# Later K gathers for the first sequence, and one exponential ahead of an output cast, in an eight-core layer stack

## The chip, the cores and the metric

The kernel runs on all 8 cores of one Trainium2 chip, each core working on 4 of the 32 batch entries. The metric is the device time in microseconds of the slowest core. Before the change it is 201.48 us, the median of 3 runs (200.87 to 201.54).

## The reference, cut to what matters

`x` (32 x 32 x 512, float32) goes through four residual layers. Layers 0 to 2 are small: a LoRA pair chosen per batch entry, a full 512x512 weight chosen per entry ("expert"), and a shared weight with a chosen low-rank part. Layer 3 is attention over a paged cache and takes nearly all the time:

```python
q = rope(rmsnorm(x @ Wq.T))            # 32 heads of 128
k = rope(rmsnorm(x @ Wk.T)); v = x @ Wv.T   # 8 heads of 128
kc = k_cache[block_table].reshape(bsz, 512, 8, 128)     # 16 pages of 32 keys
vc = v_cache[block_table].reshape(bsz, 512, 8, 128)
k_all, v_all = concat([kc, k]), concat([vc, v])         # 544 keys
scores = where(valid, einsum('bqhd,bkhd->bhqk', q, k_all) * SCALE, -1e30)
o = einsum('bhqk,bkhd->bqhd', softmax(scores), v_all)
x = x + o.reshape(bsz, seqlen, 4096) @ Wo.T
```

## The kernel before, in words

Each core holds 4 sequences of 32 tokens, 128 tokens in all. The order of all work is written out by hand, engine by engine, with semaphores between the engines.

**Projections.** The weights of layer 3 come as blocks of 1,024 KB. Blocks 0 and 1 are Wk, 2 and 3 Wv, 4 to 11 Wq, 12 to 19 Wo. SyncE's queue loads them in order (L320): blocks 0 to 3 into `w_in`, 4 to 7 into `w_more` once layer 1 is done (`l1_done`), 8 to 11 into `w_in` again as blocks 0 to 3 have been used (L315). `project(m)` on TensorE (L917) waits for block m and multiplies it with the tokens; `turn_qk` transposes the normed and rotated heads (L953) between the projections. VectorE rotates and scales (L697, L727), GpSimd adds the rotated halves from the fourth Q or K block on (L279, L280).

**K of sequence 0.** The cached keys are gathered by GpSimd's indirect DMA (L341). For sequence 0 the gather is cut in two halves, `h` 0 and 1, of the same size (`k_pairs`), each held back until a weight block has landed (L381 to L384). Its reader is `turn_k(0)` (L956, L1053, the transpose of L972), which waits for both halves and stands on TensorE ahead of `project(10)`. Behind the two gathers GpSimd's own order waits for the low part of the new keys (`kn_lo_done`, L385), places new keys for units 0 and 1, and then adds halves for the Q blocks.

**Attention.** A unit is one sequence with one K head (8 per sequence, 32 in all). For unit s: TensorE transposes K (`turn_k`, L972); ScalarE casts it to `k_hi` (L498) and VectorE takes the rest, `k_lo` (L790); TensorE computes scores in six matmuls (`scores`, L975); VectorE masks and reduces (`reduce`, L749); ScalarE takes the exponential (`exponentials`, L505); VectorE normalises (`normalise`, L759 to L766); TensorE transposes the result (`turn_p`, L999), ScalarE copies it (`copy_pt`, L514) and TensorE multiplies it with V (`values`). After each fourth unit the outputs of the group are complete (`group_done`); ScalarE casts them to the high part (`o_high`, L526) and VectorE takes the low part (`o_low`, L772).

**The round around the change.** `scores(s)` waits for `k_lo` of unit s and for `reduce(s-1)`, which frees the score banks. `k_hi` has two buffers. In round 6 the engines' orders are:

- TensorE: `scores(6)`, `turn_qk(9)`, `turn_p(4)`, `values(3)` and the new values of group 0, `turn_k(8)`; then round 7: `scores(7)`, `turn_k(9)`, `turn_p(5)`, `values(4)`; then `scores(8)`.
- ScalarE: `split_k_high(7)`, `store_qk(9)`, `copy_pt(4)`, `o_high(0)`, `exponentials(6)`; then `split_k_high(8)`, `split_k_high(9)`, `exponentials(7)`, `copy_pt(5)`.
- VectorE: `reduce(6)`, `split_k_low(7)`, `split_q_low(9)`, `normalise(5)`, `o_low(0)`; then `split_k_low(8)`, `reduce(7)`, `split_k_low(9)`, `normalise(6)`.

In the later rounds (the loop from `DEEP` = 7 on) the cast of four outputs already stands last in its round on ScalarE.

Of the kernel before, what the change touches and what calls it, by code (L numbers as in the profile page):

```python
# [34 lines left out]
KB, VB, QB, OB = 2, 2, 8, 8  # L35
# [42 lines left out]
def build(nc, a, out):  # L78
    with ExitStack() as ctx:
# [143 lines left out]
        def chunk(c):  # L223
            return slice(512 * c, 512 * (c + 1))

        def seq(b):
            return slice(S * b, S * (b + 1))
# [14 lines left out]
        def block_ready(m):  # L242

            if WRING <= m < 2 * WRING:
                return more_ready[m - WRING], 16
            return w_ready[m % WRING], 16 * max(m // WRING, 1)
# [19 lines left out]
        def split_w_low(eng, ops, c, done):  # L266

            q, part = c // KC, c % KC
            if c < AHEAD:
                eng.wait_ge(w_hi_pool, c + 1)  # L270
            else:
                eng.wait_ge(w_hi_done, c - AHEAD + 1)
            ops.tensor_tensor(w_lo[:, q % 2, chunk(part)], w_in[:, (NPRO + q) % WRING, chunk(part)],  # L273
                              w_hi[:, q % 2, chunk(part)].bitcast(F32), ALU.subtract).then_inc(done, 1)

        def add_halves(ops, n):

            c4, s4 = heads(r_cos[:, n % 2]), heads(r_sin[:, n % 2])
            ops.tensor_tensor(c4[:, :, 0:HALF], c4[:, :, 0:HALF], s4[:, :, HALF:HD], ALU.add)  # L279
            ops.tensor_tensor(c4[:, :, HALF:HD], c4[:, :, HALF:HD], s4[:, :, 0:HALF], ALU.add).then_inc(summed, 1)  # L280
# [57 lines left out]
        @block.gpsimd  # L338
        def _(pool):
            def gather(dst, table, rows, done):  # L340
                pool.indirect_dma_start(dst, None, table, bass.IndirectOffsetOnAxis(rows, 0)).then_inc(done, 16)  # L341

            nc.gpsimd.iota(positions[:], pattern=[[1, VCH], [VCH, P]], base=0, channel_multiplier=0).then_inc(numbered, 1)
            pool.wait_ge(idx_ready, 1)

            for h, (kcs, table) in enumerate(((slice(0, KC - 1), "l1_w"), (slice(KC - 1, KC), "l1_w_last"))):
                for b in range(B):
                    gather(w_exp[:, b, kcs].rearrange("p k n -> p (k n)"), a[table], e_idx[:, b:b + 1], exp_in[h])
            nc.gpsimd.memset(v_new[:].rearrange("p b g u d -> p (b g u d)"), 0.0).then_inc(v_padded, 1)
            pool.wait_ge(idx_ready, 2)  # L350

            def gather_keys(b):
                gather(k_buf[b][:].rearrange("p c n -> p (c n)"), a["k_rows"], kv_idx[:, b:b + 1], k_in[b])

            def gather_values(b):
                gather(v_buf[b % 2][:].rearrange("p c n -> p (c n)"), a["v_rows"], kv_idx[:, b:b + 1], v_in[b])

            def split_high_ahead(c):

                q, part = c // KC, c % KC  # L360
                if c == 0:

                    pool.wait_ge(kt_done, HK)
                if part == 0:
                    pool.wait_ge(*block_ready(NPRO + q))
                nc.gpsimd.tensor_copy(w_hi[:, q % 2, chunk(part)], w_in[:, (NPRO + q) % WRING, chunk(part)]).then_inc(w_hi_pool, 1)

            def place_new_keys(s):

                b, k = s // HK, s % HK  # L370
                if s >= 2:

                    pool.wait_ge(s_done, s - 1)
                nc.gpsimd.tensor_copy(k_hi[:, s % 2, L:KEYS], kn_hi[:, k, seq(b)])
                nc.gpsimd.tensor_copy(k_lo[:, s % 2, L:KEYS], kn_lo[:, k, seq(b)]).then_inc(kn_placed, 1)


            pool.wait_ge(l1_done, 1)

            pool.wait_ge(idx_ready, 3)  # L380
            for h, m in enumerate((KB + VB, KB + VB + 2)):  # L381

                pool.wait_ge(*block_ready(m))
                gather(k_buf[0][:, 2 * h:2 * h + 2].rearrange("p c n -> p (c n)"), a["k_pairs"], k0_idx[:, h:h + 1], k_in[0])  # L384
            pool.wait_ge(kn_lo_done, KB)  # L385
            place_new_keys(0)
            place_new_keys(1)
            for n in range(4, KB + QB):
                pool.wait_ge(roped, n + 1)
                add_halves(nc.gpsimd, n)  # L390
                if n == 6:
                    gather_values(0)
                elif n == 7:

                    pool.wait_ge(proj_done, 2 * WRING)
                    gather_keys(1)
                elif n == 8:
                    place_new_keys(2)
                    place_new_keys(3)
            place_new_keys(4)  # L400
            gather_values(1)
            for s in range(5, UNITS):
                if HK + 5 <= s < HK + 5 + AHEAD:

                    pool.wait_ge(p_normed, s - 3)
                    split_high_ahead(s - HK - 5)
                elif s >= SPLIT_FROM:
                    if s == SPLIT_FROM:

                        pool.wait_ge(kt_done, SPLIT_FROM)  # L410
                    pool.wait_ge(p_normed, s - 3)
                    split_w_low(pool, nc.gpsimd, s - SPLIT_FROM, w_lo_pool)
                place_new_keys(s)
                if s == 6:
                    pool.wait_ge(rn_done, KB + QB)
                    gather_keys(2)
                elif s == HK + 4:

                    pool.wait_ge(pv_done, HK)
                    gather_values(2)  # L420
                elif s == 2 * HK - 1:

                    pool.wait_ge(kt_done, 2 * HK)
                    gather_keys(3)
                elif s == 2 * HK + 4:
                    pool.wait_ge(pv_done, 2 * HK)
                    gather_values(3)
            for c in range(AHEAD, OB * KC):
                if on_pool[c]:
                    split_w_low(pool, nc.gpsimd, c, w_lo_pool)  # L430

        @block.scalar
        def _(act):
# [48 lines left out]
            def store_qk(n):  # L482

                act.wait_ge(qk_turned, n + 1)
                if n < KB:
                    nc.scalar.copy(kn_hi[:, REP * n:REP * (n + 1)],
                                   ps[:, TURN[n]].rearrange("p (h t) -> p h t", h=REP)).then_inc(qk_stored, 1)
                else:
                    nc.scalar.copy(qo_hi[:, n - KB],
                                   ps[:, TURN[n]].rearrange("p (h t) -> p t h", h=REP)).then_inc(qk_stored, 1)  # L490

            def split_k_high(s):

                act.wait_ge(kt_done, s + 1)
                if s >= 2:

                    act.wait_ge(s_done, s - 1)
                nc.scalar.copy(k_hi[:, s % 2, 0:L], ps[:, KT_BANK[s]]).then_inc(k_hi_done, 1)  # L498

            def exponentials(s):  # L500
                act.wait_ge(max_done, s + 1)
                if s >= 2:

                    act.wait_ge(p_turned, s - 1)
                nc.scalar.activation(pr[:, s % 2, 0:KEYS], sm[:, s % 2], ACT.Exp,  # L505
                                     bias=sm_min[:, s % 2:s % 2 + 1], scale=-1.0,
                                     accum_out=row_sum[:, s % 2:s % 2 + 1]).then_inc(exp_done, 1)

            def copy_pt(s):

                act.wait_ge(p_turned, s + 1)
                if s >= 2:
                    act.wait_ge(pv_done, s - 1)
                nc.scalar.copy(pt[:, s % 2], ps[:, PT_A]).then_inc(pt_copied, 1)  # L514

            def copy_new(g):

                act.wait_ge(new_turned, g + 1)
                if g >= 2:
                    act.wait_ge(group_done, g - 1)  # L520
                nc.scalar.copy(pt_new[:, g % 2], ps[:, PT_B, 0:P]).then_inc(new_copied, 1)
# [43 lines left out]
            for s in range(3, DEEP):  # L565
                split_k_high(s + 1)
                if s == 3:
                    store_qk(8)
                elif s == 6:
                    store_qk(9)  # L570
                copy_pt(s - 2)
                if s - 2 == GROUP - 1:
                    copy_new(0)
                if s - 3 == GROUP - 1:
                    o_high(0)
                exponentials(s)
            split_k_high(DEEP + 1)
            for s in range(DEEP, UNITS + 3):
                if s + 2 < UNITS:
# [575 lines left out]
```

## Time and profile before

| what | value |
|---|---|
| time, median of 3 runs | 201.48 us |
| time of the profiled execution | 201.86 us |
| its span on the slowest core (core 5) | 200.1 us |
| TensorE busy | 179.1 us (90%) |
| VectorE busy | 129.9 us (65%) |
| ScalarE busy | 110.5 us (55%) |
| GpSimd busy | 58.9 us (29%) |
| granted TensorE clock, by core | 0.997 to 1.000 |
| DMA, mean over the span | 227 GB/s |

The profiled execution's own time is 1.8 us above its span: work around the first and the last instruction. The views used below are: spans by core; the chain that ended last; the instructions of one engine in order of time (start us, us busy, engine, line, what is written <- what is read, and in square brackets the idle time before it and what released it); the DMA queues in a stretch (q1 carries SyncE's loads, q0 GpSimd's gathers: packets, MB, share of the 16 engines' time); and the issues of DMAs (size, us from issue to landing). Matmul records overlap, and their ends are modelled.

### The profile page before, as it was taken

What the parts mean: (1) busy time and instruction counts of PE and PEld (TensorE: products, weight loads), DVE (VectorE), ACT (ScalarE), POOL (GpSimd) and SP (SyncE); (2) the same over time, 40 slices, a digit from 0 to 9 for tenths busy, and PEclk for the clock granted to TensorE, in tenths of its full rate; (3) what the DMA queues carried; (4) which work ended last, traced back from release to release, by engine and by line L of the source; (5) the groups of instructions that cost most, each with busy time, mean ns of one, the idle gap of its engine ahead of it and who ended that gap; (6) DMA issues with size and microseconds to landing.
All of it is one profiled execution on the core that took longest, in us unless ns stands there. A gap on an engine that the chain in (4) does not pass through costs nothing.

```text
span 200.1 us, 3409 instructions; the slowest of 8 cores (197.4 to 200.1 us)
## 1 busy us (share of the span) xinstructions
PE 179.1 (90%) x1132; PEld 147.1 (74%) x1132; DVE 129.9 (65%) x349; ACT 110.5 (55%) x291; POOL 58.9 (29%) x118
## 2 busy tenths in 40 slices
PE   2530989999998999899999999999999999999993
PEld 2430248444443456589989999999999999999993
DVE  2053024191399789999888887979788786057770
ACT  2006010352456577788677677767877666258751
POOL 3780000001113244470311453441456540002220
PEclk9999999999999999999999999999999999999999
DMA  6999899999999928999798899608425924006601
GB/s 72 288 321 327 229 313 310 324 308 347 318 324 328 360 106 246 264 356 240 270 313 282 285 324 211 242 0 276 175 72 170 367 54 183 0 3 208 211 0 52
DMA packets 7856, 45.41 MB, mean 227 GB/s; under 512 B 1152, under 2 KB 2688, under 8 KB 4000
## 3 DMA queue, kind: packets, MB, share of 16 engines
q1 hardware_dynamic: 5504, 24.13, 37.6%
q0 software_dynamic: 2192, 20.97, 32.9%
q8 instruction: 9, 0.15, 0.3%
q10 hardware_dynamic: 144, 0.10, 0.2%
q14 instruction: 7, 0.06, 0.1%
HBM read 44.41 MB, written 0.26 MB: 223 GB/s over the span
## 4 chain that ended last, share of the span: by engine, by line
PE 52%; DVE 2%; ACT 1%; issue 1%; POOL 1%; ACTq 0%
PE ps L858 39%; PE ps L999 6%; PE ps L972 5%; DVE sm L749 1%; PE ps L1006 0%; DVE k_lo L790 0%; POOL r_cos L279 0%; ACT pr L505 0%; POOL r_cos L280 0%; DVE r_out L727 0%; DVE r_sin L697 0%; DVE r_cos L697 0%; ACT k_hi L498 0%; PE ps L953 0%; ACT r_out L595 0%
## 5 line engine op out<-in xcount | busy, mean ns | idle before, releaser
L858 PE MATMUL ps<-pt,v_buf 128*128 128x128 f32 x256 | 33.8, 275 | 0.0
L858 PEld LDWEIGHTS ps<-pt,v_buf 128*128 128x128 f32 x256 | 31.2, 192 | 0.0
L858 PE MATMUL ps<-w_in,x_t 128*128 128x512 f32 x64 | 29.1, 594 | 0.9 <-DMA w_in<-in_l_w 0.9
L505 ACT ACTIVATE pr<-sm,sm_min 128x544 f32<-128x544 f32 x32 | 24.0, 749 | 5.3 <-DVE sm_min L749 5.2
L498 ACT CAST k_hi<-ps 128x512 fp32r<-128x512 f32 x32 | 18.6, 584 | 13.3 <-PE ps L972 13.3
L273 POOL TENSOR_TENSOR w_lo<-w_in,w_hi 128x512 fp32r<-128x512 f32 x11 | 14.5, 1322 | 38.5 <-ACT w_hi L537 27.8
L749 DVE CUSTOM_DVE_ANT_0 sm<-ps,mask 128x544 f32<-128x544 f32 x32 | 23.1, 721 | 2.8 <-issue 1.9
L790 DVE TENSOR_TENSOR k_lo<-ps,k_hi 128x512 fp32r<-128x512 f32 x32 | 22.0, 689 | 3.9 <-ACT k_hi L498 3.9
L465 ACT ACTIVATE sq_out<-ps 128x128 f32<-128x128 f32 x40 | 11.1, 277 | 22.8 <-PE ps L858 21.8
L858 PE MATMUL ps<-k_hi,qo_hi 128*128 128x288 f32 x64 | 21.7, 338 | 1.6 <-DVE sm_min L749 1.5
L858 PEld LDWEIGHTS ps<-w_in,x_t 128*128 128x128 f32 x64 | 11.5, 190 | 12.7 <-issue 11.0
L514 ACT COPY pt<-ps 128x512 f32<-128x512 f32 x32 | 18.2, 570 | 3.4 <-PE ps L999 3.4
L999 PE MATMUL ps<-consts_sb,pr 128*128 128x128 f32 x128 | 19.4, 274 | 0.0
L972 PE MATMUL ps<-consts_sb,k_buf 128*128 128x128 f32 x128 | 19.0, 272 | 0.0
L858 PE MATMUL ps<-k_hi,qo_lo 128*128 128x288 f32 x64 | 18.4, 287 | 0.0
L858 PE MATMUL ps<-k_lo,qo_hi 128*128 128x288 f32 x64 | 18.3, 287 | 0.0
L766 DVE TENSOR_SCALAR pr<-pr,row_inv 128x512 f32<-128x512 f32 x32 | 15.9, 496 | 0.0
L972 PEld LDWEIGHTS ps<-consts_sb,k_buf 128*128 128x128 f32 x128 | 14.7, 140 | 1.1 <-DVE k_lo L790 0.6
L273 DVE TENSOR_TENSOR w_lo<-w_in,w_hi 128x512 fp32r<-128x512 f32 x21 | 13.4, 693 | 2.9 <-ACT w_hi L537 2.9
L999 PEld LDWEIGHTS ps<-consts_sb,pr 128*128 128x128 f32 x128 | 14.7, 141 | 0.6 <-DVE pr L766 0.2
L537 ACT CAST w_hi<-w_in 128x512 fp32r<-128x512 f32 x24 | 13.1, 617 | 3.5 <-PE ps L858 3.5
L858 PE MATMUL ps<-w_more,x_t 128*128 128x512 f32 x32 | 14.4, 592 | 0.0
(106 smaller groups left out, 335.0 us busy)
## 6 DMA issues: line engine op xcount, KB each, us to landing
w_in<-in_l_w SPq DMA_DIRECT2D x16, 1024.0 KB, 11.4
w_more<-in_l_w SPq DMA_DIRECT2D x4, 1024.0 KB, 22.5
w<-in_l_w SPq DMA_DIRECT2D x1, 1024.0 KB, 8.2
v_new<-v_tok SPq DMA_DIRECT2D x16, 32.0 KB, 10.0
w2a<-in_l_a SPq DMA_DIRECT2D x1, 320.0 KB, 6.6
x_t<-in_x_t SPq DMA_DIRECT2D x1, 256.0 KB, 4.5
w0b<-in_l_b SPq DMA_DIRECT2D x1, 256.0 KB, 5.5
w0a<-in_l_a SPq DMA_DIRECT2D x1, 256.0 KB, 6.0
```

What stands on the lines that cost most here:

```text
L273: ops.tensor_tensor(w_lo[:, q % 2, chunk(part)], w_in[:, (NPRO + q) % WRING, chunk(part)], w_hi[:, q % 2, chunk(part)].bitcast(F32), ALU.s ...
L465: nc.scalar.activation(sq_out[:], ps[:, PROJ[m], tile(h)], ACT.Square, accum_out=stat[:, n % 2, SQ, h:h + 1]).then_inc(sq_done, 1)
L498: nc.scalar.copy(k_hi[:, s % 2, 0:L], ps[:, KT_BANK[s]]).then_inc(k_hi_done, 1)
L505: nc.scalar.activation(pr[:, s % 2, 0:KEYS], sm[:, s % 2], ACT.Exp, bias=sm_min[:, s % 2:s % 2 + 1], scale=-1.0, accum_out=row_sum[:, s % ...
L514: nc.scalar.copy(pt[:, s % 2], ps[:, PT_A]).then_inc(pt_copied, 1)
L537: nc.scalar.copy(w_hi[:, q % 2, chunk(part)], w_in[:, m % WRING, chunk(part)]).then_inc(w_hi_done, 1)
L749: nc.vector.tensor_tensor_reduce(out=sm[:, p], in0=ps[:, 0:2].rearrange("p b n -> p (b n)")[:, SC:SC + KEYS], in1=mask[:, b % 2], scale=-S ...
L766: nc.vector.tensor_scalar(pr[:, p, 0:L], pr[:, p, 0:L], row_inv[:, p:p + 1], None, ALU.mult).then_inc(p_normed, 1)
L790: nc.vector.tensor_tensor(k_lo[:, s % 2, 0:L], ps[:, KT_BANK[s]], k_hi[:, s % 2, 0:L].bitcast(F32), ALU.subtract).then_inc(k_lo_done, 1)
L858: return nc.tensor.matmul(o, lhsT, rhs, start=start, stop=stop)
L972: ins = nc.tensor.transpose(ps[:, KT_BANK[s], tile(c)], k_buf[b][:, c, tile(k)], ident)
L999: ins = nc.tensor.transpose(ps[:, PT_A, tile(c)], pr[:, s % 2, tile(c)], ident)
```

## The change

Two edits. The two halves of K of sequence 0 are held back until blocks 6 and 7 have landed, and no longer 4 and 6 (KB + VB is 4). In ScalarE's loop over rounds 3 to 6, `exponentials(s)` stands ahead of `o_high(0)`; the condition holds only at s = 6, so round 6 alone differs.

```diff
@@ -378,7 +378,7 @@
             pool.wait_ge(l1_done, 1)
 
             pool.wait_ge(idx_ready, 3)
-            for h, m in enumerate((KB + VB, KB + VB + 2)):
+            for h, m in enumerate((6, 7)):
 
                 pool.wait_ge(*block_ready(m))
                 gather(k_buf[0][:, 2 * h:2 * h + 2].rearrange("p c n -> p (c n)"), a["k_pairs"], k0_idx[:, h:h + 1], k_in[0])
@@ -571,9 +571,9 @@
                 copy_pt(s - 2)
                 if s - 2 == GROUP - 1:
                     copy_new(0)
+                exponentials(s)
                 if s - 3 == GROUP - 1:
                     o_high(0)
-                exponentials(s)
             split_k_high(DEEP + 1)
```

## Rows read from the trace of the kernel before

**Rows 1.** Spans and mean granted TensorE clock, two of the cores
```profile
core 1: 200.0 us, clock 1.000
...
core 5: 200.1 us, clock 0.998
```
**Rows 2.** The chain that ended last, core 5, by engine
```profile
PE 52%; DVE 2%; ACT 1%; issue 1%; POOL 1%; ACTq 0%
```
**Rows 3.** TensorE in order of time, core 5, projections
```profile
64.88 1.98 PE L858 MATMUL ps<-w_in,x_t 128*128 128x512 f32 x4 [0.88 <-DMA w_in<-in_l_w]
...
72.73 0.60 PE L972 MATMUL ps<-consts_sb,k_buf 128*128 128x128 f32 x4
```
**Rows 4.** TensorE in order of time, core 1, same stretch
```profile
66.64 0.66 PE L953 MATMUL ps<-consts_sb,r_out 128*128 128x128 f32 x4 [0.27 <-DVE r_out L727]
```
**Rows 5.** TensorE in order of time, core 2, the same block
```profile
64.18 1.98 PE L858 MATMUL ps<-w_in,x_t 128*128 128x512 f32 x4 [0.65 <-DMA w_in<-in_l_w]
```
**Rows 6.** GpSimd in order of time, core 5
```profile
45.67 0.96 POOL L341 DMA_INDIRECT k_buf<-in_k_pairs,k_idx  x1 [30.22 <-DMA w_more<-in_l_w]
51.13 0.95 POOL L341 DMA_INDIRECT k_buf<-in_k_pairs,k_idx  x1 [4.50 <-DMA w_more<-in_l_w]
59.40 0.40 POOL L374 CAST k_hi<-kn_hi 128x32 fp32r<-128x32 f32 x1 [7.32 <-DVE kn_lo L784]
```
**Rows 7.** DMA queues, core 5, 45 to 49 us
```profile
q1 hardware_dynamic: 181, 1.34, 97.3%
```
**Rows 8.** DMA queues, core 5, 49 to 50 us, gathers
```profile
q0 software_dynamic: 1, 0.01, 1.9%
```
**Rows 9.** DMA queues, core 5, 50 to 63 us
```profile
q0 software_dynamic: 270, 2.06, 51.4%
q1 hardware_dynamic: 294, 2.12, 48.8%
```
**Rows 10.** Issue to landing, core 5, second K gather (issued in 50 to 63 us)
```profile
k_buf<-in_k_pairs,k_idx POOLq DMA_INDIRECT x1, 13.9
```
**Rows 11.** Loads of blocks 4 to 7, core 5: issue times, and time to landing
```profile
L320 SPq DMA_DIRECT2D w_more<-in_l_w x4: 328/636/784, 26.4 to 28.3; - x4
...
DMA to landing us min/median/max: 18.5/22.5/29.4
```
**Rows 12.** TensorE in order of time, core 5, rounds 6 to 9
```profile
98.93 0.60 PE L972 MATMUL ps<-consts_sb,k_buf 128*128 128x128 f32 x4
...
100.98 1.06 PE L858 MATMUL ps<-pt,v_buf 128*128 128x128 f32 x8
102.44 0.37 PE L858 MATMUL ps<-k_hi,qo_hi 128*128 128x288 f32 x1 [0.41 <-DVE sm_min L749]
...
104.25 1.06 PE L858 MATMUL ps<-pt,v_buf 128*128 128x128 f32 x8
105.06 0.38 PE L858 MATMUL ps<-k_hi,qo_hi 128*128 128x288 f32 x1
```
**Rows 13.** ScalarE in order of time, core 5, rounds 6 and 7
```profile
97.37 0.59 ACT L514 COPY pt<-ps 128x512 f32<-128x512 f32 x1
99.13 0.59 ACT L526 CAST qo_hi<-ps 128x512 fp32r<-128x512 f32 x1 [1.17 <-PE ps L858]
99.61 0.76 ACT L505 ACTIVATE pr<-sm,sm_min 128x544 f32<-128x544 f32 x1
...
100.36 1.06 ACT L498 CAST k_hi<-ps 128x512 fp32r<-128x512 f32 x2
```
**Rows 14.** VectorE in order of time, core 5, rounds 6 and 7
```profile
97.20 0.08 DVE L749 DVE_READ_ACCUMULATOR2_ANT sm_min<- 128x1 f32 x1
...
99.75 0.69 DVE L772 TENSOR_TENSOR qo_lo<-ps,qo_hi 128x512 fp32r<-128x512 f32 x1 [0.54 <-ACT qo_hi L526]
100.97 0.69 DVE L790 TENSOR_TENSOR k_lo<-ps,k_hi 128x512 fp32r<-128x512 f32 x1 [0.53 <-ACT k_hi L498]
101.57 0.72 DVE L749 CUSTOM_DVE_ANT_0 sm<-ps,mask 128x544 f32<-128x544 f32 x1
```

## The prediction

> **What bounds the kernel now.** I read the spans first. They lie within 3 us of each other, at a granted clock near 1, and the two longest cores, 1 and 5, end level [rows 1]. The time is that of the slowest, so a gain counts only where both of these have it. The chain that ended last is TensorE's for 52% of the span, and other engines hold it only a few per cent [rows 2]; from 102.44 us on it is TensorE alone until the output is copied. TensorE is thus the bound, and an edit is worth what it takes out of TensorE's idle time. Two of its waits lie where the change works:
>
> - On core 5 block 8 of the weights lands late, and TensorE idles 0.88 us [rows 3]. Core 2 has the same wait at 0.65 us [rows 5]. Core 1 hasn't; it loses 0.27 us at the transposes behind block 8, which wait for VectorE [rows 4]. The reader is to see that this stall is a matter of how transfers fall on each core.
> - In round 7 TensorE idles 0.41 us ahead of `scores(8)`, released by VectorE's `reduce(7)` [rows 12]. The cores whose timelines I read (all eight) have it at 0.39 to 0.41 us, and core 5 stands for them.
>
> **Part 1: the gathers.** Removed: nothing. Moved: two indirect DMAs of GpSimd, each of half of K of sequence 0. The first is issued now at 45.67 us, when block 4 has landed, the second at 51.13 us, behind block 6 [rows 6]. The first bytes show in the slice 49 to 50 us [rows 8], some 4.3 us after the first issue (I take 50.0). From 50 to 63 us the gathers take 51.4% of the engines and the weights 48.8%, 2.06 and 2.12 MB, so 0.16 MB/us each [rows 9]; before that the weights alone move 1.34 MB in 4 us, 0.335 MB/us [rows 7]. The gathers therefore halve the speed of blocks 7 and 8. Block 7 lands at 28.3 + 29.4 = 57.7 us [rows 11], block 8 at about 64.8 us, when TensorE resumes [rows 3].
>
> After: the first gather is issued when block 6 lands, at 51.1 us, or a little earlier as the first gather's bytes of 50 to 51 us are gone; I take 50.7. Its bytes start 4.3 us later, at 55.0. Block 7 (1.05 MB) then runs alone: 1.05 / 0.335 = 3.1 us, landing at 53.8. Block 8 has 1.2 us alone (0.40 MB) and the other 0.65 MB at 0.16 MB/us, 4.1 us: it lands at about 59.1 us, 4.9 us before TensorE wants it (64.88 - 0.88 = 64.0). The wait is gone. What is late next is VectorE's scaled head behind block 8, as on core 1: 0.27 us. Core 5 gains 0.88 - 0.27 = 0.61 us, core 2 about 0.38, core 1 nothing.
>
> The cost: K arrives later. The second gather is issued when block 7 lands, 53.8 us, and its bytes follow the first's. Both need the same 13 us at half speed, 55.0 to 68.0. Now the second lands at 51.13 + 13.9 = 65.0 us [rows 6, 10], 2 us after the shared stretch, so after at about 70.0. Its reader stands at 72.73 us [rows 3], 72.1 after the gain: a margin of 2.1 us. The other bound: if block 7 landed no earlier than now (57.7), the second would land at 57.7 + 13.9 = 71.6 us, still 0.5 us ahead. I take 70.0, as bytes over rate is what the queues show, and cost the delay at nothing; its cover is those 2.1 us, and beyond them each us costs TensorE one. Later blocks don't suffer: the bytes up to block 11 are the same, and the weights only move ahead of K.
>
> GpSimd itself waits for block 7 instead of block 6 ahead of its placing of new keys. That work waits until 59.40 us for VectorE in any case [rows 6]; the second gather is issued by 54.8, or 58.7 by the bound. Nothing is queued late, and SyncE's order is untouched.
>
> The Trainium skill ("DMA: Bandwidth & Descriptors", "Anatomy of one DMA") fits a GpSimd DMA at about 2.0 us plus bytes over 436 GB/s, 4.4 us for a gather of this size. The trace has 13.9 us and it decides; by the page's figure K would land near 58 us, and the forecast would be the same with more margin.
>
> **Part 2: the exponential.** On ScalarE `copy_pt(4)` starts at 97.37 us; then the engine idles 1.17 us until the group is complete, casts `o_high(0)` at 99.13, and only then runs `exponentials(6)` at 99.61 [rows 13]. Its input, `reduce(6)`, was ready at 97.3 [rows 14]. Swapped, the exponential starts at about 97.9 (copy 0.5 at its pace) and its 0.75 us (0.86 with the read of the sum: next instruction at 100.36) ends by 98.7, inside the idle time, 0.4 us before the group is complete. The cast still starts at 99.13, and `o_low(0)` at 99.75. Neither a loss nor a delay of `o_low` is left to allow for.
>
> `split_k_high(8)` then follows the cast at 99.61 instead of 100.36. Its other input, `turn_k(8)`, starts at 98.93 [rows 12] and takes 0.6, so about 99.6: ready. `split_k_low(8)` followed `k_hi` by 0.61 us (100.36 to 100.97), so 100.22; but VectorE is in `o_low(0)` for the 0.60 us that its 0.69 us occupies, until 100.35. So it starts at 100.35, 0.62 us earlier. `reduce(7)` follows 0.60 later, at 100.95, instead of 101.57 [rows 14]; the scores of unit 7 are complete by 100.4. `scores(8)` stood 0.87 us behind the start of `reduce(7)`, so 101.82 instead of 102.44. TensorE's own work would let it start at 101.79: in the undisturbed round scores follow values by 105.06 - 104.25 = 0.81 us, and 100.98 + 0.81 = 101.79 [rows 12]. The gain is **0.62 us** on every core. (The idle time shown, 0.41, is smaller since modelled ends overlap.) Behind it `normalise(6)`, `exponentials(7)` and `copy_pt(5)` move with VectorE and ScalarE by about the same, so the next transposes stay fed. Bounds: nothing gained, if another wait ends at the same place, and 0.65 us, TensorE's own limit. Less than nothing is excluded by the 0.4 us margin.
>
> **Sum.** Against the profiled execution (span 200.1, time 201.86): core 5 goes to 200.1 - 0.61 - 0.62 = 198.9, core 1 to 200.0 - 0.62 = 199.4. Core 1 now ends last; the time falls by 0.7 to 201.2 us. The profiled execution lies 0.38 us above the median shown, so I take the step from the median: 201.48 - 0.7 = **200.8 us**. Where the last core is one with the wait for block 8, both terms count, 1.2 us, 200.3.
>
> **The rivals.**
> 1. *Both terms on the last core.* Core 5 is one of the two longest [rows 1] and has the whole wait, so in other executions a core like it may stand alone at the end. 201.48 - 1.23 = 200.25 us; with scatter 200.1 to 200.5. Against it: core 1, as long without the wait.
> 2. *Another wait takes the place of part 2.* `split_k_high(9)` hangs on `turn_k(9)`, and the copy of the transposed probabilities on ScalarE's order; if one of these holds TensorE in round 7 or 8, the 0.62 us shrinks to 0.2 or less: 201.3 to 201.5. For it: three engines arrive within 0.1 us of each other. Against: each later step has moved by 0.6 as well.
> 3. *K is late: slower.* The second gather is now issued at 53.8 us, and from there VectorE works nearly without a gap. If its descriptors came forth only when VectorE lets go, at the second low part of the new keys, which releases GpSimd's next cast at 59.40, landing would be 59.4 + 13.9 = 73.3 plus GpSimd's own 1 us, 74.3. TensorE would stand 2.2 us at `turn_k(0)` on core 5 and 1.6 us on core 1; less the gains of 1.23 and 0.62, a loss of 1.0 us: 202.5. It decides from 72.1 us on core 5 (72.7 on core 1), and the whole is slower than before from about 73.3 on. Against it: the two issues last 0.96 and 0.95 us, and the second one's bytes follow the first's without a gap until 63 us although VectorE is busy. The Trainium skill ("SBUF — State Buffer", "SBUF: two separate sides") warns of this: a VectorE operation in a two-port mode locks GpSimd out, and the descriptors of its DMAs wait. By that rule alone the price would be a part of the 2.1 us of margin or all of it.
> 4. *Part 1 does nothing*: block 8 late for another reason, K in time. That leaves 200.8, since core 1 has no such wait.
>
> **How the numbers follow.** A measurement of this kernel can tell about 0.5% from no change, 1.0 us here: faster is below 200.5, slower above 202.5. Part 2 alone on the last core (with rival 4), 200.5 to 201.1: 0.49. Rival 1: 0.27. Rival 2: 0.16. Rival 3: 0.05, half of it beyond 202.5. Something I have not seen, such as a shift of transfers between cores: 0.03, either way. Faster: 0.27 and 0.01 of the rest, 0.28. Slower: 0.03 from rival 3 and 0.02 of the rest and of scatter, 0.05. Same: 0.67. The range from 200.1 (both terms whole on the last core, a little scatter) to 201.5 (no gain) leaves out rival 3 and tails.
>
> **What would show it.** Right: no wait for a weight block on any core after 60 us; both K gathers issued between 50 and 55 us and landed before 71; TensorE's gap at `scores(8)` gone, ScalarE's exponential of unit 6 ahead of the cast, with the cast still released by TensorE. Wrong: a wait of L972 on the gather near 72 us (rival 3); a gap of 0.2 us or more between 101 and 104 us (rival 2); or a longest core 1 us shorter than now (rival 1).

## The result and the profile after

The changed kernel takes 200.67 us, the median of 13 runs, against 201.30 us for the kernel before in as many: 0.9969 of it, 95% interval 0.9955 to 0.9983. That is 0.6 us faster, inside what was called no change. (In some executions the cores of one die run at a lower granted clock; the ratios leave these out, and where the profile of an experiment is such a one, only its other cores are read.)

Spans of four cores: 0, the two of [rows 1], and 6; cores 5 and 6 are the longest, and core 5 is the one shown below:

```profile
core 0: 196.8 us, clock 0.999
core 1: 198.0 us, clock 1.000
...
core 5: 198.7 us, clock 1.000
core 6: 198.5 us, clock 0.998
```

Core 1 fell by 2.0 us and core 5 by 1.4 against [rows 1], far more than the times did. So the spans of two executions must not be compared as they are. What differs between them is when the weights of layer 1 arrive: TensorE's first transposes behind them (L892) start between 24.9 and 27.5 us before, 24.8 and 26.8 after, and they fall differently in each execution. I therefore cut each core's span at points that the work sets: D0, the first transpose behind layer 1; D1, `turn_k(0)`; D2, `turn_k(8)`; D3, `scores(8)`; and the end. Worked out from TensorE's rows of each core and its span, us:

```
                      D0-D1         D1-D2          D2-D3        D2-end           D0-end
before, 5 cores       45.25-45.26   26.2           3.51-3.52    101.1            172.5-172.6
before, core 5        45.91         26.2           3.51         101.1            173.2
before, cores 2, 4    45.70, 45.47  26.2           3.51         101.1            173.0, 172.8
after, all cores      45.25-45.27   26.2           2.89-2.90    100.5-100.6      171.9-172.1
```

So every core gained 0.6 us in one place, and three cores another 0.2 to 0.65 in a second.

**The gathers.** GpSimd, core 5, for [rows 6]:

```profile
50.91 0.96 POOL L341 DMA_INDIRECT k_buf<-in_k_pairs,k_idx  x1 [35.99 <-DMA w_more<-in_l_w]
53.41 0.95 POOL L341 DMA_INDIRECT k_buf<-in_k_pairs,k_idx  x1 [1.54 <-DMA w_more<-in_l_w]
59.39 0.40 POOL L374 CAST k_hi<-kn_hi 128x32 fp32r<-128x32 f32 x1 [5.03 <-DVE kn_lo L784]
```

DMA queues of core 5 from 51 to 55 us, where no gather shows:

```profile
q1 hardware_dynamic: 181, 1.29, 94.7%
```

And from 55 to 68 us, for [rows 9]:

```profile
q0 software_dynamic: 276, 2.09, 50.2%
q1 hardware_dynamic: 311, 2.26, 49.1%
```

The shared stretch is as long as before and 5 us later. Issue to landing of the second gather, for [rows 10], then of block 8, issued at 37.52:

```profile
k_buf<-in_k_pairs,k_idx POOLq DMA_INDIRECT x1, 15.8
...
w_in<-in_l_w SPq DMA_DIRECT2D x1, 1024.0 KB, 18.9
```

The second gather lands at 69.2 us, block 8 at 56.4 (on the eight cores 66.1 to 69.8, and 54.0 to 56.6). TensorE's rows of core 5, for [rows 3] and [rows 4]: block 8 is taken up without a wait, what is late next is the scaled head, and `turn_k(0)` waits for nothing.

```profile
63.83 1.88 PE L858 MATMUL ps<-w_in,x_t 128*128 128x512 f32 x4
...
65.98 0.66 PE L953 MATMUL ps<-consts_sb,r_out 128*128 128x128 f32 x4 [0.27 <-DVE r_out L727]
...
72.06 0.60 PE L972 MATMUL ps<-consts_sb,k_buf 128*128 128x128 f32 x4
```

**The exponential.** ScalarE, core 5, for [rows 13]:

```profile
96.72 0.59 ACT L514 COPY pt<-ps 128x512 f32<-128x512 f32 x1
97.20 0.76 ACT L505 ACTIVATE pr<-sm,sm_min 128x544 f32<-128x544 f32 x1
...
98.48 0.59 ACT L526 CAST qo_hi<-ps 128x512 fp32r<-128x512 f32 x1 [0.42 <-PE ps L858]
98.96 0.59 ACT L498 CAST k_hi<-ps 128x512 fp32r<-128x512 f32 x1
```

VectorE, for [rows 14]:

```profile
99.09 0.69 DVE L772 TENSOR_TENSOR qo_lo<-ps,qo_hi 128x512 fp32r<-128x512 f32 x1 [0.52 <-ACT qo_hi L526]
99.70 0.68 DVE L790 TENSOR_TENSOR k_lo<-ps,k_hi 128x512 fp32r<-128x512 f32 x1
100.30 0.71 DVE L749 CUSTOM_DVE_ANT_0 sm<-ps,mask 128x544 f32<-128x544 f32 x1
```

TensorE, for [rows 12]:

```profile
98.28 0.60 PE L972 MATMUL ps<-consts_sb,k_buf 128*128 128x128 f32 x4
...
100.34 1.06 PE L858 MATMUL ps<-pt,v_buf 128*128 128x128 f32 x8
101.17 0.37 PE L858 MATMUL ps<-k_hi,qo_hi 128*128 128x288 f32 x1
```

The cast is still released by TensorE, after 0.42 us of idle time instead of 1.17. The low part of K no longer waits for `k_hi` behind `o_low`, and `scores(8)` carries no wait.

### The profile page after: what moved, and what is told of

It reads as the page before. It is cut to its first block, busy times and chain, and to the rows that moved or that the text cites. A ratio compares the mean times of both kernels' runs of the same rounds, so it can differ in the third digit from the quotient of the medians.

```text
span 198.7 us, 3409 instructions; the slowest of 8 cores (196.8 to 198.7 us)
## 1 busy us (share of the span) xinstructions
PE 179.3 (90%) x1132; PEld 147.2 (74%) x1132; DVE 129.5 (65%) x349; ACT 110.7 (56%) x291; POOL 58.9 (30%) x118
## 4 chain that ended last, share of the span: by engine, by line
PE 54%; DVE 1%; issue 1%; ACT 0%; ACTq 0%
PE ps L858 41%; PE ps L999 7%; PE ps L972 6%; PE ps L1006 0%; DVE k_lo L790 0%; DVE r_out L727 0%; DVE sm L749 0%; ACT k_hi L498 0%; PE ps L953 0%; ACT r_out L595 0%; ACTq L79 0%; DVE pr_new L765 0%; DVE pr L766 0%; DVE row_inv L759 0%; DVE sm_min L749 0%
## 5 line engine op out<-in xcount | busy, mean ns | idle before, releaser
L999 PE MATMUL ps<-consts_sb,pr 128*128 128x128 f32 x128 | 19.4, 274 | 0.0
L999 PEld LDWEIGHTS ps<-consts_sb,pr 128*128 128x128 f32 x128 | 14.7, 141 | 0.6 <-DVE pr L766 0.2
```

Of the source, the lines that this page charges most:

```text
L999: ins = nc.tensor.transpose(ps[:, PT_A, tile(c)], pr[:, s % 2, tile(c)], ident)
```

## The experiments

Ten runs follow, each with both edits unless it says otherwise; e5 is the changed kernel itself once more. D0 to D3 are the points above.

**e1, part 2 alone.** The gathers' blocks as before: `enumerate((KB + VB, KB + VB + 2))`.

> Part 2 alone, gathers behind blocks 4 and 6 as before. My theory: scores(8) starts 0.6 us earlier against turn_k(8) on every core (2.89 us behind it instead of 3.51), the wait ahead of it is gone, and the whole is 0.62 us faster (ratio 0.997). The wait for weight block 8 stays on some cores (0.3 to 0.9 us) as before. Rival, the gain came from the gathers: ratio 1.000.

Ratio 0.9965 (0.9938 to 0.9991). D2-D3 is 2.89 to 2.90 us on all eight cores. Three cores wait for block 8, the longest of them core 4, which is also the longest core of the run (199.3 us):

```profile
64.74 1.98 PE L858 MATMUL ps<-w_in,x_t 128*128 128x512 f32 x4 [1.68 <-DMA w_in<-in_l_w]
```

Its D0-D1 is 46.72 us, 1.46 above the floor of 45.26. The waits of up to 0.9 us that I had expected were too small. By time alone this kernel can't be told from the one with both edits (0.9969): as far as the times show, part 2 carries the gain.

**e2, part 1 alone.** The exponential behind the cast, as before; gathers behind 6 and 7.

> Part 1 alone, the exponential behind the cast. My theory: no core waits for block 8, both K gathers issued between 48 and 54 us and landed by 70, TensorE's wait of 0.4 us ahead of scores(8) stays on every core. The time of the slowest core falls by 0 to 0.6 us, by how often a core with the block 8 wait ends last; I expect 0.2 (ratio 0.999). Rival, the gathers carry the whole gain: ratio 0.997.

Ratio 0.9980 (0.9954 to 1.0007), so by time alone neither 0 nor 0.6 us is shut out. The traces are clear: no core waits for a weight block, D0-D1 is 45.25 to 45.29 us on all eight, and D2-D3 is 3.51 us on all eight. All second gathers were issued by 53.8 us and landed between 67.1 and 70.5, some a little later than expected. So each part acts in its own stretch, and neither changes that of the other.

**e3, the gathers earlier.**

```diff
-            for h, m in enumerate((6, 7)):
+            for h, m in enumerate((4, 5)):
```

> Both edits, but the gathers behind blocks 4 and 5, earlier than ever. If the gathers halve the speed of the weight blocks as bytes over rate say, the second gather's bytes follow the first's in any case, so the shared stretch stays 50 to 63 us and block 8 lands as late as before: waits of 0.3 to 0.9 us on some cores, and the time lies 0 to 0.4 us above the changed kernel. Rival, block 8 was late for another reason: the waits are absent here too.

Ratio 0.9968 (0.9943 to 0.9993). Three of eight cores wait for block 8, by 0.23, 0.30 and 0.66 us, so the rival falls. (The 0.23 us only replaces the 0.27 us that the transposes behind would wait: D0-D1 of that core is 45.27.) Core 7 issued its gathers at 45.90 and 48.12 us. From 45 to 50 us its DMA engines moved weights alone, and from 50 to 63 both:

```profile
q1 hardware_dynamic: 247, 1.81, 102.6%
```

```profile
q0 software_dynamic: 272, 2.08, 52.5%
q1 hardware_dynamic: 305, 2.20, 48.5%
```

That is the stretch of [rows 9] again, though the second gather was issued 3 us earlier: the first one's issue sets where it starts. In time this kernel can't be told from the changed one. The waits in one profiled execution are too few to say that it stalls less than before. Taken together, 9 of the 24 cores profiled with the gathers behind 4 and 6 or behind 4 and 5 wait for block 8 (before, e1, e3), and none of the 62 with the gathers behind 6 and 7 (after, e2, e5 to e10).

**e4, the gathers later.**

```diff
-            for h, m in enumerate((6, 7)):
+            for h, m in enumerate((8, 9)):
```

> Both edits, but the gathers behind blocks 8 and 9. My theory, K late costs TensorE one for one from its need at about 72 us on: block 8 lands near 57, block 9 near 60.5; the bytes of all are through by 71, the second gather lands at 72.5 to 73.5, and TensorE waits 0.4 to 1.4 us for the gather at turn_k(0) on every core; the time is within 0.8 us of before, and 0.4 to 1.4 us above the changed kernel. Rival, more slack than I see (landing before 72): no wait, same time as the changed kernel.

Ratio 0.9997 (0.9965 to 1.0029). Four of eight cores wait for the gather, by 0.28 to 0.63 us, the other four don't. The longest wait is core 0's:

```profile
72.50 0.65 PE L972 MATMUL ps<-consts_sb,k_buf 128*128 128x128 f32 x4 [0.63 <-DMA k_buf<-in_k_pairs,k_idx]
...
84.31 0.37 PE L858 MATMUL ps<-k_hi,qo_hi 128*128 128x288 f32 x1 [0.59 <-DVE sm_min L749]
```

Its second gather was issued at 60.39 us and took 12.1 to land, 72.5. So K was late where and when the theory put it, on half of the cores. "One for one" is wrong: D0-D1 is 46.00 us, 0.74 above the floor, but D1-D2 is 26.03 instead of 26.20. The wait for `reduce(1)` 12 us later is 0.59 us here and 0.9 in the changed kernel, as VectorE, it seems, is not held up as much as TensorE. Some 0.2 us of the delay comes back there, on all four cores that waited (D1-D2 26.03 to 26.04), whether D0-D1 had grown by 0.7 us or by 0.4; D0-end of core 0 is 172.5, 0.5 us above the changed kernel's. (Core 0's granted clock is 0.965 in this run, but 1.00 from 25 us on, so these stretches can be compared.)

**e5, the changed kernel again.**

> The changed kernel once more, on the same chip as the next three. My theory: 0.997 of the kernel before (0.6 us), no wait for a weight block or for the gather on any core, scores(8) 2.89 us behind turn_k(8).

Ratio 0.9983 (0.9960 to 1.0006), which holds 0.997 but doesn't exclude no change. D0-end is 171.9 to 172.0 us, D2-D3 2.89 to 2.90, with no wait for a weight block or gather on any core. Starts at D0 lie between 24.45 and 26.79.

**e6, work ahead of the cast.**

```diff
                 exponentials(s)
                 if s - 3 == GROUP - 1:
+                    for i in range(2):
+                        nc.scalar.copy(r_out[:, 0], v_tok[:, chunk(i)]).then_inc(padded, 1)
+                        act.wait_ge(padded, i + 1)
                     o_high(0)
```

> Both edits, and two ScalarE copies of 128x512 (about 1.1 us with their waits) between the exponential of unit 6 and the cast of four outputs. My theory, the exponential is free only by the idle 0.42 us ahead of the cast, and behind the cast VectorE's chain has no slack: the cast starts 0.6 to 0.7 us later, and scores(8) is as late, about 3.5 us behind turn_k(8), so that part 2's gain is used up and the time is 0.5 to 0.7 us above the changed kernel. Rival, the cast itself isn't on the path and only the exponential's place matters: scores(8) stays at 2.9 us.

Ratio 1.0016 (0.9999 to 1.0033) to the kernel before, whose own D2-D3 of 3.51 us becomes 3.65 to 3.67 here. ScalarE, core 5 (line numbers of this kernel are up to four higher):

```profile
97.24 1.27 ACT L578 COPY r_out<-v_tok 128x512 f32<-128x512 f32 x2
98.54 0.59 ACT L527 CAST qo_hi<-ps 128x512 fp32r<-128x512 f32 x1
```

TensorE, core 5:

```profile
97.58 0.60 PE L976 MATMUL ps<-consts_sb,k_buf 128*128 128x128 f32 x4
...
101.24 0.37 PE L862 MATMUL ps<-k_hi,qo_hi 128*128 128x288 f32 x1 [0.54 <-DVE sm_min L753]
```

The cast starts 0.96 us behind `turn_k(8)` instead of 0.20, 0.76 us later, and `scores(8)` is 0.77 us later than in the changed kernel. The copies took 1.3 us, not 1.1. The cast is on the path, and the chain from it to `scores(8)` has no slack. The exponential costs nothing only as far as it fits into the idle time ahead of the cast, of which it leaves 0.42 us.

**e7, the low part of four outputs later.** Its call for group 0 moved from round 6 to behind `normalise(6)` in round 7.

```diff
-                if (s - 3) % GROUP == GROUP - 1:
+                if (s - 3) % GROUP == GROUP - 1 and s > 6:
                     o_low((s - 3) // GROUP)
+                if s == 7:
+                    o_low(0)
```

> Both edits, and VectorE's low part of the four outputs moved from round 6 to behind normalise(6) of round 7. My theory: reduce(7) comes 0.1 to 0.3 us earlier, but TensorE is at its own pace there, so scores(8) gains at most 0.05 us and the time is that of the changed kernel. Rival, VectorE's chain still bounds: 0.2 us or more.

Ratio 0.9990 (0.9972 to 1.0008). On cores 2 to 7 D2-D3 is 2.86 to 2.88 us: 0.03 gained, as expected. But `scores(10)` follows `scores(8)` by 5.61 to 5.63 us instead of 5.25 to 5.26, and D0-end is 172.2 to 172.3. The time goes between `scores(8)` and `scores(9)`, 2.90 us apart here and 2.62 on core 6 of the changed kernel. TensorE (its lines are two higher here) and VectorE, core 6:

```profile
100.27 0.38 PE L860 MATMUL ps<-k_hi,qo_hi 128*128 128x288 f32 x1
...
103.17 0.37 PE L860 MATMUL ps<-k_hi,qo_hi 128*128 128x288 f32 x1
```

```profile
101.31 0.68 DVE L772 TENSOR_TENSOR qo_lo<-ps,qo_hi 128x512 fp32r<-128x512 f32 x1
101.91 0.48 DVE L738 TENSOR_SCALAR mask<-positions,len_b 128x512 f32<-128x512 int32 x1
102.30 0.71 DVE L749 CUSTOM_DVE_ANT_0 sm<-ps,mask 128x544 f32<-128x544 f32 x1
```

The moved step, with the mask of the third sequence, stands in the way of `reduce(8)`, which starts 2.03 us behind `scores(8)` instead of 1.50, and `scores(9)` follows when it is done (102.94 us). I had looked one round ahead and not two; the expectation of no change was wrong by 0.3 us of D0-end.

**e8, another order in VectorE's round of unit 1.** To take some of the 0.87 us ahead of `scores(2)`:

```diff
             normalise(0)
-            split_q_low(7)
-            root(8)
             split_k_low(2)
+            root(8)
             reduce(1)
+            split_q_low(7)
```

> Both edits, and on VectorE in the round of unit 1 the order normalise(0), low part of K 2, root(8), reduce(1), low part of Q 7 instead of the low part of Q 7 first. My theory: reduce(1) starts 0.3 us earlier, since the scores of unit 1 are complete by then; TensorE's wait of 0.87 us ahead of scores(2) shrinks to about 0.57, and the chain behind it moves along, so 0.3 us faster than the changed kernel. Rival, rounds 2 to 4 are bound by VectorE's sum of work, which is unchanged: the wait shrinks and comes back behind it, and the time is the same.

It has no ratio, as only two of its seven executions can be compared (201.06 and 201.31 us). D1-D2 is 26.94 to 26.97 us on all cores instead of 26.20: 0.75 us lost. The waits of TensorE in core 6 name it:

```profile
PE ps L999 <- DVE qo_lo L778: 1.6, 1, 1.6
```

`turn_p(0)` waits until six low parts of Q are done, and the sixth is that of Q 7. Neither theory had this. By the code its bank is needed by the fifth only (L999 writes bank `PT_A`, Q 7 is read from `PT_B`), so that the wait could perhaps be for five; that wasn't tried.

**e9 and e10, root(8) moved alone.** In e9 `root(8)` goes from ahead of `split_k_low(2)` to behind `reduce(1)`, in e10 to behind `reduce(2)`.

> Both edits, the low part of Q 7 left where it is (the transposed probabilities of unit 0 wait for it), and root(8) moved from ahead of the low part of K 2 to behind reduce(1). My theory, TensorE's rounds 2 to 4 hang on VectorE's sum of work and its few waits: reduce(1) starts 0.3 us earlier and the wait ahead of scores(2) falls from 0.87 to about 0.55, but rotate(9) and reduce(2) then come 0.15 us later than now, and turn_k(0) to turn_k(8) shrinks by 0.1 to 0.2 us from 26.2. Rival, the whole 0.3 us is kept.

> As the run before, with root(8) behind reduce(2), where VectorE is idle 0.23 us. My theory: the wait ahead of scores(2) falls to about 0.55, and turn_k(0) to turn_k(8) shrinks by 0.1 to 0.2 us from 26.2, as what VectorE has to do between there and the low part of K 3 is the same. Rival, the whole 0.3 us is kept since root(8) now fills the idle time.

e9: ratio 0.9961 (0.9945 to 0.9978), D1-D2 26.18 to 26.20 us, D0-end 171.9 to 172.1. The wait ahead of `scores(2)` shrank from 0.87 to 0.59 us, and 0.23 us came back at once. TensorE, core 0:

```profile
84.20 0.37 PE L858 MATMUL ps<-k_hi,qo_hi 128*128 128x288 f32 x1 [0.59 <-DVE sm_min L749]
85.84 0.66 PE L972 MATMUL ps<-consts_sb,k_buf 128*128 128x128 f32 x4 [0.23 <-DVE r_sin L697]
```

Nothing is gained, where I expected 0.1 to 0.2: `turn_k(4)` waits for `rotate(9)`, whose bank it writes, and that now stands behind `root(8)`. The slightly lower ratio (0.9961, and 0.9969 for the changed kernel) lies inside both intervals, and no stretch behind D0 is shorter than the changed kernel's.

e10: ratio 0.9985 (0.9967 to 1.0004), D1-D2 26.68 to 26.74 us, 0.5 lost. The loss shows as a wait of TensorE ahead of `scores(3)`, core 0:

```profile
87.62 0.40 PE L858 MATMUL ps<-k_hi,qo_hi 128*128 128x288 f32 x1 [0.77 <-DVE k_lo L790]
```

VectorE, core 0:

```profile
85.81 0.28 DVE L705 SCALAR_TENSOR_TENSOR stat<-stat 128x4 f32<-128x4 f32 x1
86.11 0.65 DVE L708 TENSOR_TENSOR stat<-stat 128x4 f32<-128x4 f32 x1
```

The same two operations last 0.16 us each in e9 at 83.97 and 84.16 us. Here GpSimd is adding halves, core 0:

```profile
85.33 0.73 POOL L279 TENSOR_TENSOR r_cos<-r_cos,r_sin 128x256 f32<-128x256 f32 x1 [1.91 <-DVE r_sin L697]
86.02 0.72 POOL L280 TENSOR_TENSOR r_cos<-r_cos,r_sin 128x256 f32<-128x256 f32 x1
```

VectorE's second operation ends at 86.76 us and GpSimd's second add at 86.74. The two operations took 0.6 us more than in e9, and `split_k_low(3)` stands behind them.

The gathers of e9 and e10 stand as in the changed kernel, and these runs show how thin the cover of part 1 can be. On core 2 of e10 the second gather was issued at 54.37 us and took 16.6 to land, 71.0, just when its reader starts:

```profile
k_buf<-in_k_pairs,k_idx POOLq DMA_INDIRECT x1, 16.6
```

```profile
70.97 0.66 PE L972 MATMUL ps<-consts_sb,k_buf 128*128 128x128 f32 x4
```

On core 1 of e9 the margin is 0.7 us. No core waits.

None of the versions e7 to e10 beats the changed kernel. One is left untried: e9 with `values(0)` ahead of `turn_k(4)` on TensorE, to fill the 0.23 us.

## Why the prediction was right, point by point

- **TensorE is the bound from `scores(8)` on.** Right: D2-end fell by as much as D2-D3, from 101.1 to 100.5 us, and e6 put it back at 101.2 to 101.3. The chain of [rows 2] proves less than I took from it: its shares sum to 57%, as it was followed back to about 85 us only. For the projections the evidence is the D0-D1 column.
- **Part 2, 0.62 us on every core.** D2-D3 fell from 3.51 to 2.89 us on all eight. The steps hold too: idle time ahead of the cast 0.42 us (0.4 expected), the cast not late, `split_k_low(8)` straight behind `o_low(0)`, `reduce(7)` 0.60 later. e1 has this gain without part 1, e2 lacks it. Rival 2 (another wait in its place) didn't come about: behind `scores(8)` the rounds keep their 5.25 us for two.
- **Part 1, the wait for block 8 gone and 0.27 us late next.** Right: 0.65 us on core 5 (0.61 expected), 0.44 on core 2 (0.38). Part 2 added, core 5 gained 1.3 us from D0 to the end (1.23 expected). That the gathers cause the wait, and not the place of the exponential, is shown by e1 and e3 against e2. What part 1 is worth in the time of the slowest core is not shown: e2 holds both 0 and 0.9 us. The size of the wait before was read from one execution; e1 has 1.68 us on one core.
- **Block 8 at 59.1 us** was mis-sized: 56.4. I let its bytes start when block 7 had landed, but bytes end before the landing (the second gather's large share ends at 68 us, its landing is 69.2). An estimate from that, 1.2 us more of block 8 at full speed, gives about 57; no run tests this reason. It changed nothing, since TensorE takes the block at 63.8.
- **K lands at 70.0 us.** 69.2 on core 5, with the bytes 5 us later as worked out: margin 2.9 us against `turn_k(0)`, where 2.1 was expected. e4 used the margin up. But one core doesn't stand for all here: the margin is 2.0 to 4.2 us over the eight cores of the changed kernel, 1.0 on core 7 of e2, and about nothing on core 2 of e10.
- **"Beyond them each us costs TensorE one"** was too high: some 0.2 us came back on each waiting core in e4, as the next wait for VectorE shrank.
- **Both gathers issued between 50 and 55 us**, the sign that was named, holds on cores 1, 2, 5 and 6. On cores 0, 3, 4 and 7 the first was issued at 48.0 to 49.2 us, as block 6 landed earlier there.
- **Rival 3** did not happen in the changed kernel: the second issue lasts 0.95 us on all eight cores, and the gathers' bytes follow each other with VectorE busy. A lock-out of GpSimd by VectorE, which the Trainium skill ("SBUF — State Buffer", "SBUF: two separate sides") describes, does show in a small form in e1, where it held an issue up by some 0.5 us (last section). Such a delay exists, then, but no gather landed as late as 74.3 us; the latest, in e4, came at 72.6.
- **The last core gains part 2 and not always part 1: 0.7 us.** Measured 0.63 us by medians, 0.31% (0.17 to 0.45%). The step from 201.48 met a kernel before whose median over 13 runs is 201.30; that 200.8 lies 0.1 us from the result is in part luck. So is the number for the last core: I had core 1 end last at 199.4, and it ended at 198.0, as its start D0 came 1.5 us earlier in that execution. Where the last core is one that waited (rival 1) the gain is larger in that execution. But the starts differ by up to 2.6 us from core to core and the waits by less, so it is mostly the start that sets the longest core, and the change doesn't touch it. I had not said so.

## What to carry to other kernels

Ahead of a cast that waits for another engine, idle time on its own engine can take work that is ready; put that first, if it fits the idle time, and count what hangs behind the cast. Where two streams shared the DMA engines here, each moved 0.16 MB/us instead of 0.335: the one with slack goes behind the one whose reader comes first. The margin to its own reader is worked out in bytes, and then read on every core and in more than one execution. A step moved out of a full engine's way has to be followed for two rounds and through every buffer that it holds: three of the four moves tried here lost 0.3 to 0.75 us, and the fourth gained nothing. And where the starts of the cores scatter by more than a change is worth, measure it from a point behind the scatter.

## What the runs showed of the hardware

- The first bytes of a gather came some 4 us after its issue while weights filled the DMA engines: issues at 45.67, 45.90 and 50.91 us, first bytes near 50, 50 and 55. An earlier second issue (e3) did not bring the shared stretch forward.
- VectorE's operation with two inputs in SBUF, 128x4, took 0.65 us instead of 0.16 while GpSimd was adding in SBUF (e10). The Trainium skill ("SBUF — State Buffer", "Who interferes with whom") says that such an operation and a GpSimd operation that reads SBUF take turns whole; the trace agrees, since the operation ends within 0.02 us of the GpSimd add that had begun 0.09 us before it.
- A gather's issue on GpSimd lasts 0.95 to 0.96 us, but up to 1.48 where VectorE's scaling operation (L727, both inputs in SBUF) runs as it begins; it then ends some 0.84 us behind that operation. In e1 this befell three cores: their first gathers landed 12.7 to 13.0 us after the issue, the other five 12.0 to 12.3. Whether the landing suffers stays open, as before and e3 show no such split (12.2 to 13.0 where the issue took 1.09 us or more, 11.9 to 12.9 elsewhere). Core 6 of e1:

```profile
44.31 1.48 POOL L341 DMA_INDIRECT k_buf<-in_k_pairs,k_idx  x1 [29.14 <-DMA w_more<-in_l_w]
```

```profile
44.26 0.69 DVE L727 SCALAR_TENSOR_TENSOR r_out<-r_cos,stat 128x512 f32<-128x512 f32 x1
```

- Cores of one execution differ by up to 1.7 us in the wait for the same transfer (e1: none on core 5, 1.68 us on core 4). A saving there shows in the time only when such a core ends last.
